# Moving four input loads of a graph kernel from SyncE's DMA queue to ScalarE's

## The chip, the cores and the metric

The kernel runs on one core of one Trainium2 chip. The metric is the device time of one execution in microseconds (us). Every time below is from a profiled execution or from timed runs of the same program.

## The reference

The inputs are node features `x` (1354 x 64, float32), a dense adjacency matrix `adj` (1354 x 1354, float32, a weighted sparse pattern with a full diagonal), two numbers theta, a 64 x 64 weight W and a bias b. Cut to what matters:

```
def _laplacian(A):
    d = jnp.sum(A, axis=-1)
    dinv = 1.0 / jnp.sqrt(d)
    return A * dinv[:, None] * dinv[None, :]

def _poly(A, theta):              # I + t0 A + t1 A A
    t = jax.nn.sigmoid(theta)
    P = jnp.eye(N); seg = P
    for i in range(2):
        seg = seg @ A
        P = P + seg * t[i]
    return P

S = _laplacian(_poly(_laplacian(adj), theta))
rank = jnp.argsort(jnp.argsort(-S, axis=-1), axis=-1)
S = S * (rank < 4)                # the four largest of each row
y = (S @ x) @ W.T + b
return _layernorm(x + y, axis=-1)
```

The heavy part is the product A A of 1354 x 1354 matrices, in a precision close to float32, since it decides which four entries of a row are the largest.

## The kernel before, in words

**Tiles.** The matrix is cut into T = 11 tiles of 128 rows, numbered 0 to 10; the last has 74 rows. One tile, `A[:, t, :]`, is 128 partitions x 1354 float32, 677 KB. All eleven stay in SBUF. The order in which they are worked on is `ORDER` (L40): 0, 1, 2, 3, 4, 5, 6, 10, 7, 8, 9. The first two tiles (`NT = 2`) are loaded in two halves, cut at column 640 (`HALF`). Below, 0L and 0R are the left and right half of tile 0, 1L and 1R those of tile 1.

**What is done with a tile.** Its rows are divided by their sums, and the result is kept as a high float16 part `RH` and a low float16 part `RL`. For tiles 0 and 1, ScalarE sums the left half (`left_sum`, L373 to L376, an ACTIVATE and the read of its accumulator), VectorE the right half (`left_hi`, L530 to L542: L533 sums, L537 joins the two sums, L539 takes the reciprocal, L541 writes the high part of the left half), and ScalarE writes the high part of the right half (`right_hi`, L380). For the other tiles ScalarE sums the whole row (`row_sum`, L362), VectorE takes the reciprocal (L508), and one of them writes the high part: VectorE for tiles 2, 4, 6, 8 (`own_hi`, L513), ScalarE for the rest (`hi_part`, L370). VectorE then writes the low part of every tile (`lo_part`, L519), and GpSimd copies the last columns of `RH` behind the low part (L326 to L328).

**TensorE.** It begins with warm-up matmuls (L759). Then it transposes the blocks of tiles 0 and 1 (`transpose_blocks`, L776); ScalarE (`copy_first`, L385) and VectorE (`fill`, L526) copy the transposes to `RT`. In between it projects x by W (`project`, L801; it needs `xt` and `wt`, the two loads that count on `small_landed`). Output rows of tiles 0 and 1 are then accumulated together over k in `ORDER` as each tile k becomes ready (L831 to L840). The output rows of the other tiles follow, each a sum over all eleven k with up to three products (high x high, high x low, low x high; `product`, L785 to L791). The transposes of tiles 2 to 10 are made by DMA from SyncE (L247 to L259).

**Queues of DMAs.** Loads are issued by two engines. SyncE issues 0L, xt, 1L, 1R, then tiles 2, 3, 4, 5, 6, 10 (in two pieces), 7, 8, 9, then theta and the bias (L233 to L241), and after that the transposes, each behind waits for `lo_ready` and `mixed_ready`. ScalarE issues 0R (L388) and wt (L389) at its start. It then waits for a memset of VectorE and runs one dummy activation (L391), ahead of which the compiler places ScalarE's first table load. Then come `left_sum(0)`, `right_hi(0)`, `copy_first(0)`, the same for tile 1, `row_sum(2)`, and from then on `row_sum` of the next tile ahead of `hi_part` of the current one (L392 to L401). In the profile SyncE's queue is q1 and ScalarE's is q10; "SPq" and "ACTq" in the profile are the two sequencers that issue.

**Order.** All of it is written out by hand; there is no planner. Each tile's landing has its own semaphore, `adj_landed[t]`, for tiles 0 and 1 of the right half alone, and `left_landed[t]` for the left halves.

Of the kernel before, what the change touches and what calls it, by code (L numbers as in the profile page):

```python
# [6 lines left out]
def build_poly_top4_gnn(nc, x, x_t, adj, theta, w_t, b, out):  # L7
# [16 lines left out]
    N, C = x.shape  # L24
    P = 128
# [11 lines left out]
    NT = 2  # L37


    ORDER = [0, 1, 2, 3, 4, 5, 6, T - 1] + list(range(7, T - 1))  # L40
# [20 lines left out]
    HALF = 5 * P  # L61
# [10 lines left out]
    with ctx:  # L72
# [3 lines left out]
        A = sb("A", [P, T, N], fp32)  # L76
# [41 lines left out]
        wt_sb = prod[:, 2, 0:2 * C]  # L118
# [31 lines left out]
        adj_landed = [sem(f"adj_landed{t}") for t in range(T)]  # L150
        small_landed = sem("small_landed")
# [79 lines left out]
        @block.sync  # L231
        def _(sp):
            sp.dma_start(A[:, 0, 0:HALF], adj[0:P, 0:HALF]).then_inc(left_landed[0], 16)  # L233
            sp.dma_start(xt_sb, x_t[:, :]).then_inc(small_landed, 16)
            sp.dma_start(A[:, 1, 0:HALF], adj[P:2 * P, 0:HALF]).then_inc(left_landed[1], 16)
            sp.dma_start(A[:, 1, HALF:N], adj[P:2 * P, HALF:N]).then_inc(adj_landed[1], 16)
            for t in ORDER[NT:]:
                for a, z_ in [(0, P)] if t < T - 1 else [(0, SPLIT), (SPLIT, LAST)]:
                    sp.dma_start(A[a:z_, t, :], adj[t * P + a:t * P + z_, :]).then_inc(adj_landed[t], 16)
            sp.dma_start(th[:, :], theta.partition_broadcast(P)).then_inc(theta_landed, 16)  # L240
            sp.dma_start(b_row[:, :], b.partition_broadcast(P)).then_inc(b_landed, 16)  # L241

            def send_blocks(i):

                sp.wait_ge(lo_ready, at[i])
                sp.wait_ge(mixed_ready, at[i])
                sp.dma_start_transpose(RT[:, SENT:BH + BL, i * P:(i + 1) * P],  # L247
                                       RL[:, i, (SENT - BH) * P:NL]).then_inc(sent_landed[i], 16)

            def transpose_by_dma(i):  # L250

                n = P if i < T - 1 else PITCH - (T - 1) * P
                sp.wait_ge(lo_ready, at[i])
                sp.wait_ge(mixed_ready, at[i])
                if i == T - 1:
                    sp.wait_ge(dup_landed, 48)
                sp.dma_start_transpose(RT[:, 0:BH, i * P:i * P + n],
                                       RH[0:n, i, 0:BH * P]).then_inc(rt_landed[i - NT], 16)
                sp.dma_start_transpose(RT[:, BH:BH + BL, i * P:i * P + n], RL[0:n, i, :]).then_inc(rt_landed[i - NT], 16)  # L259

            def to_every_partition(n, row):

                sp.wait_ge(colt_ready, n + 1)
                for q in range(4):
                    dst = col_dram[n].rearrange("(t q c) -> q t c", q=4, c=32)[q]
                    sp.dma_start(dst, col_t[32 * q:32 * q + T, :]).then_inc(col_stored[n], 16)
                sp.wait_ge(col_stored[n], 64)
                if n == 2:
                    sp.wait_ge(row_free, T)
                sp.dma_start(row[:, :], col_dram[n][0:N].partition_broadcast(P)).then_inc(row_landed[n], 16)  # L270

            def transposed(tiles):

                for i in tiles:
                    sp.wait_ge(rt_landed[i - NT], 32)
                    sp.sem_inc(rt_ready, 1)  # L276

            send_blocks(0)
            send_blocks(1)
            transpose_by_dma(2)  # L280
            transpose_by_dma(3)
            sp.wait_ge(lo_ready, at[T - 1])
            sp.wait_ge(mixed_ready, at[T - 1])
            sp.dma_start(RH[LAST:LAST + DUP, T - 1, :], RH[0:DUP, T - 1, :]).then_inc(dup_landed, 16)
            sp.dma_start(RH[LAST + DUP:P, T - 1, :], RH[DUP:K1, T - 1, :]).then_inc(dup_landed, 16)
            sp.dma_start(RL[LAST:K2, T - 1, 0:N], RH[K1:LAST, T - 1, :]).then_inc(dup_landed, 16)
            transposed([2])
            to_every_partition(0, row_a)
            transposed([3])
            transpose_by_dma(4)  # L290
            transpose_by_dma(T - 1)
            transposed([4])
            for i in range(5, 8):
                transpose_by_dma(i)
            transposed([5, 6])
            to_every_partition(1, row_b)
            sp.wait_ge(y_stored, 32)
            sp.wait_ge(acc_ready, 2)
            sp.dma_start(y_late[:, :, :], y_dram[NE:N, :].rearrange("(b p) c -> p b c", p=P)).then_inc(y_late_landed, 16)
            transposed([7, T - 1])  # L300
            for i in (8, 9):
                transpose_by_dma(i)
            transposed([8, 9])
            to_every_partition(2, row_a)

            sp.dma_start(xres[:, 0:T - 1, :], x[0:(T - 1) * P, :].rearrange("(t p) c -> p t c", p=P)).then_inc(xres_landed, 16)
            sp.dma_start(xres[0:LAST, T - 1, :], x[(T - 1) * P:N, :]).then_inc(xres_landed, 16)
            for q, i in enumerate(SEQ):
                sp.wait_ge(o_ready, q + 1)
                sp.dma_start(out[i * P:i * P + rows(i), :], o[0:rows(i), q % 2, :]).then_inc(o_stored[q % 2], 16)  # L310
            sp.wait_ge(o_stored[0], 16 * (T - T // 2))
            sp.wait_ge(o_stored[1], 16 * (T // 2))
# [45 lines left out]
        def _(act):  # L358
# [14 lines left out]
            def left_sum(t):  # L373
                act.wait_ge(left_landed[t], 16)
                nc.scalar.activation(RH[:, t, 0:HALF], A[:, t, 0:HALF], ACT.Copy, scale=1.0 / S,
                                     accum_out=dS[:, t:t + 1]).then_inc(left_summed, 1)  # L376

            def right_hi(t):
                act.wait_ge(rd_ready, t + 1)
                nc.scalar.activation(RH[:, t, HALF:N], A[:, t, HALF:N], ACT.Copy,  # L380
                                     scale=rdS[:, t:t + 1]).then_inc(hi_right, 1)
# [4 lines left out]
                                     ACT.Copy).then_inc(first_fill, 1)  # L386

            act.dma_start(A[:, 0, HALF:N], adj[0:P, HALF:N]).then_inc(adj_landed[0], 16)  # L388
            act.dma_start(wt_sb, w_t[:, :]).then_inc(small_landed, 16)  # L389
            act.wait_ge(cols_set, 1)  # L390
            nc.scalar.activation(std[:, 0:1], rdS[:, 0:1], ACT.Copy)  # L391
            left_sum(0)  # L392
            right_hi(0)
            copy_first(0)
# [598 lines left out]
```

## Time and profile before

| what | value |
|---|---|
| median of three runs | 218.2 us (217.55 to 218.33) |
| the profiled execution's own time | 217.81 us |
| its span (first to last instruction) | 215.8 us |
| TensorE matmuls busy | 209.9 us, 97% of the span |
| VectorE busy | 163.2 us, 76% |
| GpSimd busy | 82.3 us, 38% |
| ScalarE busy | 51.5 us, 24% |
| granted TensorE clock | 1.0 of full speed throughout |
| chain that ended last | 95% TensorE, 2% DMA, 1% VectorE, 1% ScalarE |
| DMA bytes | 19.57 MB, of which 7.33 MB are the adjacency matrix |

The page cuts the span in 40 slices of 5.4 us. The DMA engines are busy at 0.6 of the first slice and at 0.9 or more of the next four, which is where the adjacency matrix comes in (222, 388, 404, 314 and 221 GB/s); TensorE is at 0.7 in the first slice, 0.8 in the second and at 0.9 or more in every later one but the last. A line of the timeline gives the start, the duration, the engine, the line of the kernel, the operation and, in brackets, how long the engine was idle before it and what released it. A line of DMA issues gives the time from issue to landing last.

### The profile page before, as it was taken

How to read it: one execution, taken by the hardware profiler on the slowest of the kernel's cores; microseconds unless marked ns; L12 is line 12 of the kernel's file. 1: busy time of each engine (PE TensorE's matmuls, PEld its weight loads, DVE VectorE, ACT ScalarE, POOL GpSimd, SP SyncE). 2: the span in 40 equal slices, each digit the busy share in tenths (PEclk: the TensorE clock that was granted, in tenths of full speed). 3: DMA queues.
4: the chain of work that ended last, by engine and by line, in shares of the span. 5: the costliest groups of instructions: out<-in, count | busy, mean ns of one | idle time of the engine just before them, and what ended most of it. 6: DMA issues, size and time to landing. Idle time of an engine off the chain costs nothing.

```text
span 215.8 us, 3695 instructions
## 1 busy us (share of the span) xinstructions
PE 209.9 (97%) x1390; PEld 116.7 (54%) x1390; DVE 163.2 (76%) x288; ACT 51.5 (24%) x68; POOL 82.3 (38%) x108
## 2 busy tenths in 40 slices
PE   7899999999999999999999999999999999999993
PEld 6655555545555555555555555555568655546692
DVE  1897986099924999379999999999149149599984
ACT  4698979040002000002020020110020361100001
POOL 4447996010014000006666484664501502615350
PEclk9999999999999999999999999999999999999999
DMA  6999995999919700330010010100100100100010
GB/s 222 388 404 314 221 232 116 155 190 198 208 36 227 162 0 0 119 77 12 16 21 18 12 26 20 18 18 12 33 0 3 33 10 0 21 13 18 16 32 6
DMA packets 36009, 19.57 MB, mean 91 GB/s; under 512 B 32868, under 2 KB 33096, under 8 KB 35996
## 3 DMA queue, kind: packets, MB, share of 16 engines
q1 hardware_dynamic: 32798, 17.13, 33.8%
q0 software_dynamic: 1408, 1.44, 3.5%
q10 hardware_dynamic: 1790, 0.83, 1.4%
q8 instruction: 7, 0.11, 0.3%
q14 instruction: 6, 0.05, 0.1%
HBM read 11.83 MB, written 0.71 MB: 58 GB/s over the span
## 4 chain that ended last, share of the span: by engine, by line
PE 95%; DMA 2%; DVE 1%; ACT 1%; issue 0%; DVEq 0%
PE acc L788 85%; PE acc L870 4%; DMA A<-adj_dram 2%; PE acc L864 2%; PE tp L776 1%; PE acc L941 1%; PE acc L879 1%; PE acc L948 1%; PE acc L960 1%; ACT RT L385 0%; PE acc L952 0%; DVE RH L533 0%; DVE RH L541 0%; PE acc L801 0%; PE acc L877 0%
## 5 line engine op out<-in xcount | busy, mean ns | idle before, releaser
L788 PE MATMUL acc<-RH,RT 128*128 128x512 f16 (+3 forms) x651 | 143.2, 348 | 0.2 <-ACT RT L385 0.2
L788 PEld LDWEIGHTS acc<-RH,RT 128*128 (+1 forms) x651 | 62.8, 98 | 58.6 <-issue 0.7
L788 PE MATMUL acc<-RL,RT 128*128 128x512 f16 (+4 forms) x341 | 85.5, 347 | 0.0
L353 POOL DMA_INDIRECT row_b<-y_scratch,idx x44 | 50.4, 1145 | 82.2 <-DVE idx L642 69.0
L788 PEld LDWEIGHTS acc<-RL,RT 128*128 (+3 forms) x341 | 33.0, 97 | 30.4
L427 ACT ACTIVATE prod<-acc,t1s 128x1354 f32<-128x1354 f32 x8 | 11.1, 1386 | 56.7 <-PE acc L788 36.5
L619 DVE SCALAR_TENSOR_TENSOR prod<-A,c,prod 128x1354 f32<-128x1354 f32 (+1 forms) x9 | 14.5, 1609 | 13.3 <-ACT prod L427 7.2
L579 DVE SCALAR_TENSOR_TENSOR row_a<-A,row_b 128x1354 bf16<-128x1354 f32 (+1 forms) x11 | 16.5, 1563 | 7.1 <-DMA row_b<-col_scratch 7.1
L635 DVE TENSOR_TENSOR prod<-prod,row_a 128x1354 f32<-128x1354 f32 (+5 forms) x14 | 17.7, 1267 | 5.4 <-DMA row_a<-col_scratch 4.9
L579 DVE SCALAR_TENSOR_TENSOR row_b<-A,row_a 128x1354 bf16<-128x1354 f32 (+1 forms) x11 | 16.5, 1567 | 6.5 <-DMA row_a<-col_scratch 6.5
L519 DVE SCALAR_TENSOR_TENSOR RL<-A,rdS,RH 128x1354 f16<-128x1354 f32 (+1 forms) x11 | 18.2, 1657 | 3.8 <-ACT RH L370 3.3
L446 ACT ACTIVATE std<-mv,eps 128x1 f32<-128x1 f32 (+1 forms) x11 | 3.2, 292 | 60.7 <-DVE mv L665 59.1
L690 DVE MAX8 top<-prod 128x8 f32<-128x1354 f32 (+1 forms) x10 | 15.7, 1571 | 0.3
L642 DVE FIND_INDEX8 idx<-top,prod 128x8 uint32<-128x1354 f32 (+1 forms) x10 | 15.6, 1562 | 0.0
L327 POOL COPY RL<-RH 128x74 f16<-128x74 f16 (+1 forms) x11 | 14.1, 1283 | 0.0
L655 DVE SCALAR_TENSOR_TENSOR row_b<-row_b,wgt 128x64 f32<-128x64 f32 (+1 forms) x40 | 11.3, 283 | 1.1
L362 ACT ACTIVATE RH<-A 128x1354 f16<-128x1354 f32 (+1 forms) x9 | 11.8, 1318 | 0.0
L864 PE MATMUL acc<-RH,RT 128*32 128x512 f16 (+1 forms) x84 | 10.1, 355 | 0.0
L870 PE MATMUL acc<-RH,RT 128*32 128x450 f16 x42 | 10.0, 353 | 0.0
L335 POOL COPY RT<-RT 128x16 f16<-128x16 f16 x20 | 2.8, 198 | 15.7 <-SPq L276 15.7
L326 POOL COPY RL<-RH 128x54 f16<-128x54 f16 (+1 forms) x11 | 4.6, 421 | 10.2 <-ACT RH L380 5.3
L879 PE MATMUL acc<-RL,RT 128*16 128x512 f16 (+3 forms) x33 | 8.1, 353 | 0.0
(124 smaller groups left out, 150.3 us busy)
## 6 DMA issues: line engine op xcount, KB each, us to landing
A<-adj_dram SPq DMA_DIRECT2D x8, 677.0 KB, 11.7
row_a<-col_scratch SPq DMA_DIRECT2D x2, 677.0 KB, 5.1
row_b<-y_scratch,idx POOLq DMA_INDIRECT x44, 2.5
row_b<-col_scratch SPq DMA_DIRECT2D x1, 677.0 KB, 4.7
A<-adj_dram SPq DMA_DIRECT2D x2, 320.0 KB, 4.6
prod<-xt_dram SPq DMA_DIRECT2D x1, 384.0 KB, 4.5
A<-adj_dram ACTq DMA_DIRECT2D x1, 357.0 KB, 4.0
A<-adj_dram SPq DMA_DIRECT2D x1, 357.0 KB, 5.8
```

Source lines behind the costliest of these rows:

```text
L327: nc.gpsimd.tensor_copy(RL[0:m, t, N + K1:N + P], RH[0:m, t, c:N])
L353: pool.indirect_dma_start(z[0:P, q % 2, k, :], None, y_dram[:, :], bass.IndirectOffsetOnAxis(ap=idx[0:P, q % 2, k:k + 1], axis=0)).then_in ...
L362: nc.scalar.activation(RH[0:m, t, :], A[0:m, t, :], ACT.Copy, scale=1.0 / S, accum_out=dS[0:m, t:t + 1]).then_inc(sums_ready, 1)
L519: nc.vector.scalar_tensor_tensor(out=RL[0:m, t, 0:N], in0=A[0:m, t, :], scalar=rdS[0:m, t:t + 1], in1=RH[0:m, t, :], op0=ALU.mult, op1=ALU ...
L579: nc.vector.scalar_tensor_tensor(out=halves[0:m, h, :], in0=A[0:m, t, :], scalar=1.0, in1=row[0:m, :], op0=ALU.mult, op1=ALU.mult, accum_o ...
L619: then(nc.vector.scalar_tensor_tensor(out=prod[0:m, s, :], in0=A[0:m, i, :], scalar=c0[0:m, i:i + 1], in1=prod[0:m, s, :], op0=ALU.mult, o ...
L635: then(nc.vector.tensor_tensor(place, place, row_a[0:m, a:z_], ALU.mult))
L642: nc.vector.max_index(idx[0:m, q % 2, :], top[0:m, :], prod[0:m, s, :]).then_inc(picked, 1)
L690: then(nc.vector.max(top[0:m, :], prod[0:m, q % SLOTS, :]))
L788: last = nc.tensor.matmul(acc[0:m, place, to:to + z_ - a], RT[0:rows_k, block_k, bass.ds(i * P, m)], moving[0:rows_k, k, a:z_], start=k == ...
L864: nc.tensor.matmul(acc[r * STRIP:(r + 1) * STRIP, 0, a:z_], RT[0:rows_k, block_k, at_row:at_row + STRIP], moving[0:rows_k, k, a:z_], start ...
L870: return nc.tensor.matmul(acc[3 * STRIP:4 * STRIP, 0, r * BANK:r * BANK + SIDE], RT[0:rows_k, block_k, at_row:at_row + STRIP], moving[0:ro ...
```

## The change

Three loads move from SyncE to ScalarE: 1R, tile 2 and tile 4. On ScalarE the load of wt, which stood ahead of the dummy activation, now stands behind it in program order, and the three moved loads stand behind wt. SyncE issues 0L, xt, 1L, then tiles 3, 5, 6, 10, 7, 8, 9, theta and the bias. Semaphores, sizes and readers are as they were, and no engine's computation changes. The new line has `[3, 5, 6, *ORDER[ORDER.index(6) + 1:]]`, which is 3, 5, 6, 10, 7, 8, 9.

```diff
@@ -233,8 +233,7 @@
             sp.dma_start(A[:, 0, 0:HALF], adj[0:P, 0:HALF]).then_inc(left_landed[0], 16)
             sp.dma_start(xt_sb, x_t[:, :]).then_inc(small_landed, 16)
             sp.dma_start(A[:, 1, 0:HALF], adj[P:2 * P, 0:HALF]).then_inc(left_landed[1], 16)
-            sp.dma_start(A[:, 1, HALF:N], adj[P:2 * P, HALF:N]).then_inc(adj_landed[1], 16)
-            for t in ORDER[NT:]:
+            for t in [3, 5, 6, *ORDER[ORDER.index(6) + 1:]]:
                 for a, z_ in [(0, P)] if t < T - 1 else [(0, SPLIT), (SPLIT, LAST)]:
                     sp.dma_start(A[a:z_, t, :], adj[t * P + a:t * P + z_, :]).then_inc(adj_landed[t], 16)
             sp.dma_start(th[:, :], theta.partition_broadcast(P)).then_inc(theta_landed, 16)
@@ -386,9 +385,12 @@
                                      ACT.Copy).then_inc(first_fill, 1)
 
             act.dma_start(A[:, 0, HALF:N], adj[0:P, HALF:N]).then_inc(adj_landed[0], 16)
-            act.dma_start(wt_sb, w_t[:, :]).then_inc(small_landed, 16)
             act.wait_ge(cols_set, 1)
             nc.scalar.activation(std[:, 0:1], rdS[:, 0:1], ACT.Copy)
+            act.dma_start(wt_sb, w_t[:, :]).then_inc(small_landed, 16)
+            act.dma_start(A[:, 1, HALF:N], adj[P:2 * P, HALF:N]).then_inc(adj_landed[1], 16)
+            for t in (2, 4):
+                act.dma_start(A[:, t, :], adj[t * P:(t + 1) * P, :]).then_inc(adj_landed[t], 16)
             left_sum(0)
             right_hi(0)
             copy_first(0)
```

## Rows read from the trace of the kernel before

**Rows 1.** The chain of waits in order of time: start us, us, what.
```profile
0.73 4.04 DMA A<-adj_dram
...
4.88 0.60 DVE RH L533
...
13.60 144.30 PE acc L788 x753
```

**Rows 2.** The timeline of the head, ScalarE and one line of VectorE.
```profile
1.20 0.44 ACTq L389 DMA_DIRECT2D prod<-wt_dram  x1
...
1.67 1.28 ACT L391 ACT_TABLE_LOAD   x1 [1.67 <-PEq L979]
...
2.96 0.20 ACT L391 ACTIVATE std<-rdS 128x1 f32<-128x1 f32 x1
...
4.60 0.74 ACT L375 ACTIVATE RH<-A 128x640 f16<-128x640 f32 x1 [1.44 <-DMA A<-adj_dram]
...
5.24 0.19 ACT L375 ACTIVATION_READ_ACCUMULATOR RH<-A 128x1 f32 x1
...
5.83 0.16 DVE L537 SCALAR_TENSOR_TENSOR dS<-twice,dS 128x1 f32<-128x1 f32 x1
```

**Rows 3.** The timeline of ScalarE and its issues, 33 to 36 us.
```profile
33.47 0.39 ACTq L414 DMA_DIRECT2D y_scratch<-prod  x1
...
33.90 0.94 ACTq L416 DMA_DIRECT2D y_scratch<-prod  x1
34.99 1.28 ACT L408 ACT_TABLE_LOAD   x1
```

**Rows 4.** DMA issues: KB, us from issue to landing (wt, 1R, tile 2).
```profile
prod<-wt_dram ACTq DMA_DIRECT2D x1, 64.0 KB, 4.9
...
A<-adj_dram SPq DMA_DIRECT2D x1, 357.0 KB, 5.8
...
A<-adj_dram SPq DMA_DIRECT2D x1, 677.0 KB, 7.2
```

**Rows 5.** The timeline where tile 1 comes in.
```profile
7.35 1.11 PE L801 MATMUL acc<-prod 128*128 128x128 f32 x8
...
8.78 0.93 DVE L533 SCALAR_TENSOR_TENSOR RH<-A 128x714 f16<-128x714 f32 x1
...
10.14 0.55 DVE L541 TENSOR_SCALAR RH<-A,rdS 128x640 f16<-128x640 f32 x1
...
10.22 0.66 PE L801 MATMUL acc<-prod 128*128 128x128 f32 x4
```

**Rows 6.** Two stretches: busy PE, PEld, DVE, ACT, POOL; clock, DMA share, GB/s.
```profile
9.00:15.00 6.00, 6.00 (x51) 3.88 (x49) 5.86 (x11) 4.72 (x8) 2.89 (x5) 1.00 1.02 416
16.00:18.50 2.50, 2.50 (x15) 1.25 (x14) 1.20 (x3) 1.75 (x3) 1.31 (x2) 1.00 1.00 206
```

**Rows 7.** DMA queues in 2.6 to 4.6 us: packets, MB, share.
```profile
q1 hardware_dynamic: 156, 0.39, 53.7%
q10 hardware_dynamic: 154, 0.34, 43.3%
```

**Rows 8.** The timeline of SyncE's issues: 1R, then tiles 2 to 9.
```profile
2.11 0.43 SPq L236 DMA_DIRECT2D A<-adj_dram  x1
2.58 5.51 SPq L239 DMA_DIRECT2D A<-adj_dram  x10
```

**Rows 9.** The timeline where tiles 2 to 4 are taken up.
```profile
12.38 1.32 ACT L362 ACTIVATE RH<-A 128x1354 f16<-128x1354 f32 x1
...
15.01 1.32 ACT L362 ACTIVATE RH<-A 128x1354 f16<-128x1354 f32 x1
...
15.39 1.68 DVE L519 SCALAR_TENSOR_TENSOR RL<-A,rdS,RH 128x1354 f16<-128x1354 f32 x1
...
16.30 1.89 PE L788 MATMUL acc<-RH,RT 128*128 128x512 f16 x9
...
17.18 1.42 ACT L370 ACTIVATE RH<-A,rdS 128x1354 f16<-128x1354 f32 x1 [0.75 <-DVE rdS L508]
```

## The prediction

> **What bounds the kernel now.** I read the page first (busy shares, the slices), then the chain of waits, then the timeline of the first 20 us engine by engine, then the DMA issues of that stretch one at a time. The chain begins with the right half of adjacency tile 0 landing, 4.04 us after its issue at 0.73; VectorE takes it up at 4.88; from 13.60 us on TensorE's own matmuls are one unbroken piece of 144.30 us, and TensorE also makes nearly all of what follows [rows 1]. So the kernel is TensorE behind a head of 13.6 us. After the head, nothing that another engine or a DMA does counts unless it comes so late that TensorE has to stop for it. Inside the head and just behind it, what counts is whether a load lands after the instruction that reads it could have started. The change touches only loads and their issue, so the question is one of margins.
>
> **What the change moves.** Six pieces: (a) ScalarE's table load loses the wt issue ahead of it; (b) wt is issued behind table load and dummy activation; (c) ScalarE's stream gets three more issues (1R, tile 2, tile 4) ahead of its first sum; (d) 1R's landing; (e) tiles 2 and 4 landing; (f) everything left on SyncE. ("1L", "1R": left and right half of tile 1.)
>
> (a) The wt issue starts at 1.20 and takes 0.44, and the table load follows at 1.67 [rows 2]. Without it the table load starts about 0.47 earlier, at 1.20. What it lets go earlier is the activation at 2.96, and then the first sum, which starts at 4.60 after 1.44 us of waiting for a DMA [rows 2]. So it is worth 0: that landing is late next.
>
> (b), (c) There are four issues (wt, 1R, 2, 4) where there was one. Two readings are possible. Near 33 us ScalarE issues the y store (L414) at 33.47 while the table load of L408, earlier in program order, starts only at 34.99 [rows 3]: the queue that issues runs ahead of the engine's own work. Then the four issues stand at about 1.25, 1.7, 2.2 and 2.65, beside the table load, and cost nothing. If instead they wait for the activation to end, they start at 1.20 + 1.28 + 0.20 = 2.70 (with gaps) and, at the 0.47 from issue to issue that the first ones show (1.20 to 1.67), end at 4.58, still ahead of 4.60. If that cover went, there is more: the first sum ends at 5.24 + 0.19 = 5.43 and its reader L537 starts at 5.83 [rows 2], 0.40 us of slack. I take 0. The bounds: 0 below (the landing at 4.60 excludes a gain), and above the slowest issue I find on ScalarE, 0.94 us (L416) [rows 3]: 2.70 + 4 x 0.94 = 6.46, + 0.83 for the sum = 7.29, less 5.83 = 1.46 us late.
>
> wt itself: it landed at 1.20 + 4.9 = 6.10 although issued early [rows 4], because it stood behind 0R in ScalarE's queue, which landed at 4.77 [rows 1]. Issued at 2.70 it has 2 us until that queue is free for it; its landing stays near 6.1, at worst 2.70 + 4.9 = 7.6. TensorE reads it first at 7.35 [rows 5]. I take 0; the worst case costs about 0.25.
>
> (d) This is the tightest. The 16 DMA engines are full and move 416 GB/s [rows 6]: 677 KB (a whole tile, 0.693 MB) takes 1.67 us, the 357 KB of a right half 0.88, the 320 KB of a left half 0.79. Two queues that both have work get packet for packet the same: in 2.6 to 4.6 us SyncE's queue (q1) moved 156 packets and ScalarE's (q10) 154 [rows 7]. A packet here is a row of a tile, so a right half going beside a whole tile moves its 357 KB while 677 KB go by. Now 1R was issued at 2.11 and landed 5.8 later, at 7.91 [rows 4, 8]. After the change it follows wt in ScalarE's queue, so it begins at 5.8 (wt's landing less about 0.3 of tail). Some five eighths of its rows go beside rows of 1L and three eighths beside rows of tile 3: 0.88 + 5/8 x 0.79 + 3/8 x 1.67 = 2.0, so it ends at 7.8 and lands at 8.1. The bounds are all rows beside 1L (0.88 + 0.79: lands 7.8) and all beside tile 3 (0.88 + 1.67: lands 8.65). The reader L533 starts at 8.78, with no idle ahead of it [rows 5]: VectorE is busy with the low part of tile 0 until then. All three are in time, by 0.1 to 1.0 us. If the cover were gone, a landing d after 8.78 would shift VectorE by d, and with it L541 (10.14 + 0.55 = 10.69), for which TensorE's next transposes wait; TensorE itself is busy with the projection until 10.22 + 0.66 = 10.88 [rows 5]. So d costs d - 0.2. 1L becomes some 0.5 us later than now, but ScalarE reads it only after its copy, at 8.47.
>
> (e) Tile 2 landed at 2.58 + 7.2 = 9.78 [rows 4, 8]. Now it follows 1R on ScalarE's queue from 7.8 on and goes row for row beside a whole tile: 2 x 1.67 = 3.3, ends 11.1, lands 11.4 (bounds 11.1 to 12.0). Its reader, the row sum, starts at 12.38, behind a copy of ScalarE's own [rows 9]. Behind that lies more: TensorE reaches tile 2 at 16.30 + 6 of 9 matmuls (6/9 x 1.73, nine at the pace of the row) = 17.4, and the low part it waits for ends at 15.39 + 1.68 = 17.07 [rows 9]. So tile 2 has 0.9 us, and 0.3 more before TensorE stops. Tile 4 ends 3.3 after tile 2, at 14.4, and lands at 14.8 (bounds 14.5 to 15.3); its row sum starts at 15.01, and behind it ScalarE idles 0.75 until 17.18 [rows 9]. So even 15.3 costs nothing. Tiles 3 and 5, now interleaved with these, land about when they did or sooner. 0 for all.
>
> (f) By 15 us the same bytes have been moved as before, since the engines were full before and are full now; tile 6 and all later ones, theta, bias and the transposes behind them come when they came. SyncE's queue has three issues less, but its next step (L247, at 10.06) waits for GpSimd's copies, not for its own issues. 0.
>
> **The sum.** 0 + 0 + 0 + 0 + 0 + 0 = 0. The profiled execution has a span of 215.8 and a time of 217.81, 0.2% under the median of 218.2; the change of 0 is put on the median: 218.2 us.
>
> **The rivals.**
> - *Slower: ScalarE is held up by its own issues.* The four issues wait for the table load and go slowly, and the first sum of tile 0 becomes the late one in place of the landing at 4.60. It decides from (5.83 - 0.83 - 2.70) / 4 = 0.575 us an issue. SyncE's ten issues at L239 take 5.51 us together, 0.55 each [rows 8], just under it; L416's 0.94 is over it. At 0.94 it costs 1.46 us, all on the chain: 219.7. Against it: L414, issued ahead of L408's table load. 6%.
> - *Slower: the table load is followed by a drain that the issues wait for.* The activation starts at 2.96, the load's own end (1.67 + 1.28) [rows 2], so the trace shows no drain here, and the sum goes by that: 0. I give a hidden one 1%, anywhere up to the 1.46 us above. The Trainium skill, "ScalarE: Activation LUTs", section "What ACT_TABLE_LOAD costs", puts a switch to another set at the load of 1283 ns and a drain of about 1380 ns; by it, an estimate, issues behind both would end near 5.96, the first sum would be 0.96 us late, and the time 219.2. On the load the trace agrees (1.28), on the drain it does not.
> - *Slower: a queue loses turns, or the DMA engines are slow just then.* If ScalarE's queue lost one whole-tile turn (1.67), 1R would land at 9.8, 1.0 after 8.78: 219.0. A stretch as that of 16 to 18.5 us, where the engines were full but moved only 206 GB/s [rows 6], would do the same if it fell on 6 to 8.5: also about 219.0 to 219.3. Against the first speak 156 and 154 packets; the second needs bad luck. 5%.
> - *Faster: the head gets shorter.* 0R, first in its queue, would have to land sooner. Nothing ahead of it is taken away, and even then 0L's landing at 4.60 holds ScalarE: at most 0.28 us (4.88 to 4.60), 217.9, which can't be told from no change. More than that would need an effect that I don't see. 5% for more than 0.5%.
> - *The change doesn't do what it says*: the loads go out before the table load ends, not behind it. I hold this to be likely (over half), and it is inside the forecast, since the time is the same either way.
>
> **How the numbers follow.** Forecast "nothing moves": 83%. About 0.5% (1.1 us) is what a measurement of this kernel can tell from no change. Faster by more: 5%. Within: 83%. Slower: 6% + 1% + 5%, that is 12%. The three runs of before reach from 217.55 to 218.33, so the low end is 217.5. The high end takes in the 1.0 us of a late 1R: 219.2. The 219.7 of the first rival is left out.
>
> **What would show it.** The chain of waits still begins with a 4.0 us DMA and has its unbroken piece of TensorE start at about 13.6. ScalarE's table load starts near 1.2, its first sum at 4.6. L533's second run at 8.8 and ScalarE's first whole-tile sum at 12.4 wait for no DMA. Landings: 1R near 8.1, tile 2 near 11.4, tile 4 near 14.8. Wrong, if TensorE is idle before the transposes at 10.8 or between 13.6 and 25, or if the waits have a DMA of A ahead of L533 (second), L362 or L375 (second) with more than 0.2 us.

## The result, and the profile after

The changed kernel takes 218.34 us (median of 15 runs, 217.62 to 218.84), the kernel before 217.69 us (15 runs beside it). The ratio is 1.0022, with a 95% interval of 1.0012 to 1.0031. The prediction was "no change", 218.2 us. The time lies in its range and within the 0.5% that it called no change, but with 15 runs a side the interval leaves 1.000 out: the change costs about half a microsecond (0.22% of 217.69). The forecast of no movement missed that, and the rest of this document looks for it.

The chain of waits of the kernel after (start us, us, what), beside [rows 1]:

```profile
0.73 4.08 DMA A<-adj_dram
...
4.92 0.60 DVE RH L535
...
13.69 144.30 PE acc L790 x753
```

The shape is as forecast. TensorE's unbroken piece is 144.30 us long in both and starts 0.09 us later; the span grew from 215.8 to 215.9 us. The timeline of the head of the kernel after, to compare with [rows 2, 5, 9]:

```profile
1.19 1.28 ACT L389 ACT_TABLE_LOAD   x1 [1.19 <-PEq L981]
1.26 0.38 ACTq L390 DMA_DIRECT2D prod<-wt_dram  x1
...
1.66 0.45 ACTq L391 DMA_DIRECT2D A<-adj_dram  x1
...
2.15 0.45 ACTq L393 DMA_DIRECT2D A<-adj_dram  x1
...
2.63 0.94 ACTq L393 DMA_DIRECT2D A<-adj_dram  x1
4.64 0.74 ACT L374 ACTIVATE RH<-A 128x640 f16<-128x640 f32 x1 [1.95 <-DMA A<-adj_dram]
...
8.81 0.93 DVE L535 SCALAR_TENSOR_TENSOR RH<-A 128x714 f16<-128x714 f32 x1
...
12.48 1.32 ACT L361 ACTIVATE RH<-A 128x1354 f16<-128x1354 f32 x1
...
15.65 1.33 ACT L361 ACTIVATE RH<-A 128x1354 f16<-128x1354 f32 x1 [0.45 <-DMA A<-adj_dram]
```

The four issues go out beside the table load (1.19 to 2.47), not behind it. Then the landings, from the DMA issues of the kernel after (KB, us from issue to landing; 1R, tile 2, tile 4), beside [rows 4]:

```profile
A<-adj_dram ACTq DMA_DIRECT2D x1, 357.0 KB, 7.1
...
A<-adj_dram ACTq DMA_DIRECT2D x1, 677.0 KB, 10.1
...
A<-adj_dram ACTq DMA_DIRECT2D x1, 677.0 KB, 13.0
```

1R lands at 1.66 + 7.1 = 8.8 (forecast 8.1, bounds to 8.65), tile 2 at 12.25 (11.4, to 12.0), tile 4 at 15.6 (14.8, to 15.3). All three are 0.7 to 0.9 us later than worked out and outside their bounds. The trace also keeps the time of each of the sixteen increments by which a load counts on its semaphore; the load has landed with the last. I read them as the ends of sixteen shares, one for each DMA engine; the trace doesn't name the engine. In this execution the fifteenth came at 8.04, 11.41 and 14.73 us, within 0.1 us of the forecast landings, and the sixteenth 0.75, 0.84 and 0.89 us behind it. So what was late was a single share on ScalarE's queue (by its steady lag probably the same one for all three loads), while on SyncE's queue the last increment of tiles 3 and 5 came within 0.02 us of the fifteenth.

In this one execution 1R still comes just as VectorE takes it up at 8.81, so nothing waits for it, and only tile 4 is waited for (0.45 us at 15.65, of which nothing reaches TensorE). One profile thus doesn't show the loss; the runs and the profiles of the experiments do.

### The profile page after: what moved, and what is told of

The parts are those of the page before. It is cut to its first block, busy times and chain, and to the rows that moved or that the text cites. A ratio compares the mean times of both kernels' runs of the same rounds, so it can differ in the third digit from the quotient of the medians.

```text
span 215.9 us, 3695 instructions
## 1 busy us (share of the span) xinstructions
PE 210.2 (97%) x1390; PEld 117.2 (54%) x1390; DVE 163.3 (76%) x288; ACT 51.6 (24%) x68; POOL 82.7 (38%) x108
## 4 chain that ended last, share of the span: by engine, by line
PE 95%; DMA 2%; DVE 1%; ACT 1%; issue 0%; DVEq 0%
PE acc L790 85%; PE acc L872 4%; DMA A<-adj_dram 2%; PE acc L866 2%; PE tp L778 1%; PE acc L943 1%; PE acc L881 1%; PE acc L950 1%; PE acc L962 1%; ACT RT L384 0%; PE acc L954 0%; DVE RH L535 0%; DVE RH L543 0%; PE acc L803 0%; PE acc L879 0%
## 5 line engine op out<-in xcount | busy, mean ns | idle before, releaser
L692 DVE MAX8 top<-prod 128x8 f32<-128x1354 f32 (+1 forms) x10 | 15.7, 1571 | 0.3
L644 DVE FIND_INDEX8 idx<-top,prod 128x8 uint32<-128x1354 f32 (+1 forms) x10 | 15.6, 1562 | 0.0
L657 DVE SCALAR_TENSOR_TENSOR row_b<-row_b,wgt 128x64 f32<-128x64 f32 (+1 forms) x40 | 11.4, 285 | 1.1
## 6 DMA issues: line engine op xcount, KB each, us to landing
A<-adj_dram SPq DMA_DIRECT2D x6, 677.0 KB, 14.8
```

Source lines behind the costliest of these rows:

```text
L644: nc.vector.max_index(idx[0:m, q % 2, :], top[0:m, :], prod[0:m, s, :]).then_inc(picked, 1)
L692: then(nc.vector.max(top[0:m, :], prod[0:m, q % SLOTS, :]))
```

## The experiments

The theories: **R**, 1R lands after VectorE is free for it; **S**, tiles 2 and 4 on ScalarE's queue are what costs (e1 to e3 were expected with R and S together, as **L**); **W**, moving wt behind the dummy activation costs; **N**, there is nothing but measurement. Each result has the ratio to the kernel before on the same chip with its 95% interval. "Head end" is where the piece of 144.30 us starts in the one profiled execution; "span" is that execution's; "median span" is that of all runs of the row, to be read against the kernel before on the same chip, 215.6 (e0 to e7) or 215.5 (e9 to e11). e5 and e8, where TensorE or ScalarE waits much longer, are told in the text.

| kernel | 1R lands | wait for it | head end | span | median span | ratio |
|---|---|---|---|---|---|---|
| before (first profile) | 7.9 | 0 | 13.60 | 215.8 | | |
| after (first profile) | 8.8 | 0 | 13.69 | 215.9 | 216.1 | 1.0022 (1.0012 to 1.0031) |
| e0 before again | 8.2 | 0 | 13.52 | 215.8 | 215.5 | 1.001 (0.999 to 1.003) |
| e1 change again | 9.0 | 0.58 | 13.80 | 216.0 | 216.2 | 1.0017 (1.0003 to 1.0031) |
| e2 wt alone | 8.6 | 0.19 | 13.43 | 215.7 | 215.6 | 1.0000 (0.9985 to 1.0016) |
| e3 loads alone | 8.8 | 0.35 | 13.64 | 215.9 | 216.2 | 1.0033 (1.0017 to 1.0050) |
| e4 1R and wt alone | 9.5 | 1.14 | 14.36 | 216.6 | 216.2 | 1.0015 (1.0000 to 1.0030) |
| e6 1R ahead of wt | 6.7 | 0 | 13.82 | 216.1 | 216.25 | 1.0017 (1.0002 to 1.0032) |
| e7 the change, 1R ahead of wt | 6.9 | 0 | 14.16 | 216.4 | 216.2 | 1.0012 (0.9996 to 1.0028) |
| e9 1R and wt exchanged | 6.7 | 0 | 13.20 | 215.4 | 215.5 | 0.9984 (0.9969 to 0.9999) |
| e10 44 warm-up matmuls | 8.5 | 0.20 | 13.36 | 215.6 | 215.5 | 0.9991 (0.9978 to 1.0004) |
| e11 both | 6.6 | 0 | 13.23 | 215.5 | 215.5 | 0.9998 (0.9983 to 1.0014) |

In every row, span less head end is 202.2 or 202.3 us: whatever these edits do to the span, they do ahead of 13 to 14 us. That speaks against S already, since TensorE first needs tiles 2 and 4 behind the head.

**e0, the kernel before against itself.** 

> The kernel before, unchanged, as a candidate against itself: it measures what the comparison calls a difference when there is none. All theories: ratio 1.000, interval within 0.999 to 1.001. If it comes out at 1.002, the +0.22% of the change is not told apart from the measurement.

1.001 (0.999 to 1.003): a single comparison of 12 runs can't tell 0.2% for sure. The execution's time scatters more than its span. By spans the kernel before has a median of 215.6 us (35 runs, 215.4 to 216.0), and the e1 runs one of 216.2 (12 runs, 215.7 to 216.3): 0.6 us more. The chain of e0 doesn't begin with a DMA, as that of [rows 1] does, but with TensorE's own 48 warm-up matmuls:

```profile
1.58 5.32 PE acc L759 x48
...
13.52 144.30 PE acc L788 x753
```

The first transposes start behind them at 6.70, though VectorE had written their input by 6.33. Where TensorE is late in this way, VectorE's work on tile 1, and so 1R, has a few tenths of room.

**e1, the change again.** 

> The changed kernel once more. Theory L (loads: 1R, tile 2 or tile 4 lands too late in some executions) and theory W (the moved wt issue) both: ratio 1.002 (1.001 to 1.003), span some 0.1 to 0.8 us above before. Theory N (measurement only): 1.000.

1.0017: it repeats, N falls. This profile has the wait that the first one lacked. Its chain of waits:

```profile
1.66 7.32 DMA A<-adj_dram
...
9.00 0.58 DVE RH L535
...
10.34 0.56 DVE RH L543
...
10.95 0.68 PE tp L778 x8
...
13.80 2.29 PE acc L790 x12
```

The chain no longer begins with 0R but with the issue of 1R at 1.66: the load lands at 8.98, VectorE takes it up at 9.00, and TensorE's transposes wait for VectorE's result until 10.95. The timeline has the waits:

```profile
4.44 0.90 DVE L535 SCALAR_TENSOR_TENSOR RH<-A 128x714 f16<-128x714 f32 x1 [3.33 <-DMA A<-adj_dram]
...
9.00 0.90 DVE L535 SCALAR_TENSOR_TENSOR RH<-A 128x714 f16<-128x714 f32 x1 [0.58 <-DMA A<-adj_dram]
...
10.95 0.68 PE L778 MATMUL tp<-ident,RH 128*128 128x128 f16 x8 [0.29 <-DVE RH L543]
```

Of 0.58 us of lateness 0.29 reach TensorE. The first line matters as much as the second. Here 0R was taken up at 4.44, not at 4.88 [rows 1]: in the two first profiles 0R landed at 4.8 us, in all the twelve profiles of the experiments at 4.3 to 4.4. Everything of VectorE's behind it moves up by the same 0.4, so it is free for 1R at 8.3 to 8.5, not at 8.78.

**e2, wt alone** (the kernel before with this edit):

```diff
-            act.dma_start(wt_sb, w_t[:, :]).then_inc(small_landed, 16)
             act.wait_ge(cols_set, 1)
             nc.scalar.activation(std[:, 0:1], rdS[:, 0:1], ACT.Copy)
+            act.dma_start(wt_sb, w_t[:, :]).then_inc(small_landed, 16)
```

> Only wt moves behind the dummy activation; 1R, tiles 2 and 4 stay on SyncE. Theory W: 1.002. Theory L: 1.000, table load at 1.2, wt landing near 6.1, first sum at 4.6.

1.0000, spans as before (median 215.6): W falls. wt landed at about 5.7, and its new place cost nothing, as steps (a) and (b) said. But 1R, still on SyncE's queue, landed at 8.6 here and was waited for: the kernel before has no margin either in such an execution.

**e3, the loads alone** (the changed kernel with wt back ahead of `act.wait_ge(cols_set, 1)`). 

> 1R, tile 2 and tile 4 on ScalarE's queue, wt issued ahead of the table load as before. Theory L: 1.002, with 1R landing within some tenths of 8.8 us or tile 4 after 15.0. Theory W: 1.000.

1.0033, median span 216.2. VectorE waits 0.35 us for 1R. e2 and e3 together leave the three moved loads.

**e4, 1R and wt alone** (the changed kernel without the loop over tiles 2 and 4 on ScalarE, SyncE's loop again over `ORDER[NT:]`). 

> Only 1R (and wt behind the dummy activation) on ScalarE's queue; tiles 2 and 4 stay on SyncE in their old order. Theory R (1R is late): the whole loss stays, span +0.5 us over before, ratio 1.002 to 1.003, 1R landing at 8.7 to 9.0 and VectorE waiting for it. Theory S (tile 2 or tile 4 is late): ratio 1.000.

1.0015, with an interval that just touches 1; the median span is 216.2 against 215.6 of before, as large a loss as that of the whole change. So 1R is enough, and the spans show nothing that tiles 2 and 4 add. This profile shows the longest wait. It is not the typical execution: its span of 216.6 is the longest of the twelve (215.6 to 216.6).

```profile
9.56 0.90 DVE L533 SCALAR_TENSOR_TENSOR RH<-A 128x714 f16<-128x714 f32 x1 [1.14 <-DMA A<-adj_dram]
...
11.51 0.68 PE L776 MATMUL tp<-ident,RH 128*128 128x128 f16 x8 [0.86 <-DVE RH L541]
```

Since 1R is the only load left on ScalarE's queue behind wt here, its rows can be counted. The DMA queues of e4 in the stretches 6 to 7, 7 to 8, 8 to 8.5 and 8.5 to 9 us (packets, MB, share of the engines; q10 is ScalarE's queue, semaphore writes are among the packets):

```profile
q10 hardware_dynamic: 62, 0.17, 44.7%
q10 hardware_dynamic: 41, 0.10, 25.8%
q10 hardware_dynamic: 8, 0.01, 9.4%
q10 hardware_dynamic: 7, 0.01, 6.0%
```

The bulk has been moved by 8.0, about as step (d) worked out (7.8). The landing is at 9.5 (8.7 to 9.0 was expected): it is the last few rows, 0.02 MB of 0.37, that take the other 1.5 us. The records of the single packets and of the sixteen increments say where the time goes, and that the shares of a load end apart on SyncE's queue too (1R; us from the start):

| kernel | 1R's queue | first increment | last row ends | last increment: landed |
|---|---|---|---|---|
| before | SyncE | 7.18 | 7.55 | 7.90 |
| e0 | SyncE | 7.00 | 7.88 | 8.25 |
| e2 | SyncE | 7.20 | 8.30 | 8.61 |
| e10 | SyncE | 7.06 | 8.22 | 8.54 |
| after | ScalarE | 7.34 | 8.15 | 8.79 |
| e1 | ScalarE | 7.25 | 8.41 | 8.97 |
| e3 | ScalarE | 7.37 | 8.08 | 8.82 |
| e4 | ScalarE | 7.20 | 9.01 | 9.54 |

The sixteen shares of one load end 0.7 to 1.5 us apart with 1R on SyncE's queue, while ScalarE's is empty, and 1.4 to 2.3 us apart with 1R behind wt on ScalarE's. Where 1R goes early on ScalarE's queue, as in e6, e7, e9 and e11 below, they end only 0.6 to 1.0 us apart. In the table, it takes 0.3 to 0.4 us from the last row's end to the landing on SyncE's queue and 0.5 to 0.7 on ScalarE's. The profile of [rows 4], from which the margin was read, has the earliest landing and the smallest spread of this table.

**e5, tiles 2 and 4 late** (the changed kernel with 1R back on SyncE and, on ScalarE, after `right_hi(0)`, these lines; the rest of the edit is left out here):

```diff
+            act.wait_ge(rd_ready, 1)
+            for t in (2, 4):
+                act.dma_start(A[:, t, :], adj[t * P:(t + 1) * P, :]).then_inc(adj_landed[t], 16)
```

> 1R back on SyncE behind 1L; tiles 2 and 4 on ScalarE's queue, but issued only once the reciprocal of tile 0 is there (about 6.2 us), so that their rows don't stand beside those of 1R. Theory R: ratio 1.000, span as before, 1R landing near 8.2, even if tile 4 lands after 15 us and ScalarE waits some tenths for it. Theory S: the loss of 0.5 us stays or grows, since tiles 2 and 4 land later still.

1.0084 (1.0058 to 1.0109). It didn't tell R from S. 1R was in time (8.3), and the transposes of tile 1 started at 10.36, 0.4 us earlier than in e0; but the issues at 5.76 made tile 2 land late (its row sum waits 1.56 us, to 13.66) and tile 4 at 18.3 (1.96 us more). TensorE then stops twice in the timeline of e5:

```profile
18.10 0.74 PE L791 MATMUL acc<-RH,RT 128*128 128x512 f16 x3 [0.88 <-DVE RL L522]
...
22.95 0.74 PE L791 MATMUL acc<-RH,RT 128*128 128x512 f16 x3 [1.24 <-DVE RL L522]
```

0.88 + 1.24 = 2.1 us is most of the loss (the median span is 217.85, 2.25 above that of before). It is what S would look like if it were true, and no other profile of these has a stop of TensorE behind the head. It also gives the margin: tile 4 may land at 15.7 for nothing (e1, e3), but not at 18.3.

**e6, 1R first** (the kernel before with 1R taken from SyncE and issued on ScalarE between 0R and wt). 

> The kernel before with one issue moved: 1R on ScalarE's queue directly behind 0R, ahead of wt; tiles all on SyncE. 1R then has no turns of wt ahead of it. Theory R: 1R lands near 6.4, wt near 6.9 (TensorE reads it at about 7.2), span as before or 0.1 to 0.2 us less, ratio 0.999 to 1.000. Theory Q (a load of A is slow on ScalarE's queue, wherever it stands there): 1R after 8 us, ratio 1.002.

1.0017, a miss. 1R landed early (6.7), so a load of A is not slow on ScalarE's queue as such, and Q falls. But wt, now behind 1R, landed at 7.9, not 6.9, and the projection waited. The loss is clear by the spans: 216.0 to 216.4 us in all twelve runs, against 215.3 to 215.9 of before. The projection's line of e6's timeline:

```profile
7.95 1.16 PE L801 MATMUL acc<-prod 128*128 128x128 f32 x8 [0.86 <-DMA prod<-wt_dram]
```

The wait moved from VectorE to TensorE. **e7, the change with 1R and wt exchanged in order on ScalarE**, does the same with tiles 2 and 4 there too. 

> The changed kernel with two issues exchanged: ScalarE's queue holds 0R, 1R, wt, tile 2, tile 4. Theory R: the loss goes, ratio 1.000 (0.999 to 1.001), 1R near 6.5, although tiles 2 and 4 are still on ScalarE's queue and tile 4 still lands at 15 to 15.7. If wt then lands after 7.3, up to 0.3 us come back through the projection. Theory S: ratio 1.002.

1.0012, the projection starts at 8.29 after a wait of 1.19 us (its row: `[1.19 <-DMA prod<-wt_dram]`), median span 216.2, that of e6 within 0.05. So the expectation of R was wrong in size here, and e6 and e7 are, after e4 and the change, the second pair in which tiles 2 and 4 on ScalarE's queue make no difference to the median span: for the change as it stands, S has nothing left but e5's self-made delay.

**e8, wt on SyncE** (the changed kernel with wt taken from ScalarE and issued on SyncE behind xt). 

> The changed kernel with wt on SyncE's queue behind xt: ScalarE's queue holds 0R, 1R, tile 2, tile 4, and no small load. Theory R: 1R lands near 6.9 and wt before 7.1, so neither is waited for, and the loss goes although tiles 2 and 4 are on ScalarE's queue: median span 215.5 to 215.7, ratio 1.000. Theory S (tiles 2 and 4 on ScalarE's queue cost the 0.5 us themselves): span 216.2, ratio 1.002.

1.0106 (1.0077 to 1.0136), the largest loss, and expected by neither theory. Queues of e8 in the stretch 6 to 9 us (packets, MB, share):

```profile
q10 hardware_dynamic: 186, 0.88, 71.5%
q1 hardware_dynamic: 203, 0.33, 29.3%
```

ScalarE's queue is mostly at tile 2 and then tile 4, with rows of 5416 bytes; SyncE's is mostly at wt (512) and 1L (2560). The packets are nearly equal in number, so the queue with short rows gets 0.33 of 1.21 MB. wt lands at 8.5, and 1L, a 320 KB load issued at 2.11, at 11.0:

```profile
8.60 1.16 PE L803 MATMUL acc<-prod 128*128 128x128 f32 x8 [1.40 <-DMA prod<-wt_dram]
...
11.05 0.74 ACT L375 ACTIVATE RH<-A 128x640 f16<-128x640 f32 x1 [2.79 <-DMA A<-adj_dram]
```

An urgent load in short rows, put beside a whole tile on the other queue, pays a long row for each of its own. Here tiles 2 and 4 on ScalarE's queue do cost: e9, which follows, has 1R and wt as e8 has them, with the tiles all on SyncE behind 1L, and its median span is 2.5 us shorter (215.5 against 218.0, same chip). The change has the same sharing in it, as step (d) priced it (1R beside 1L and tile 3). How much of the change's own half microsecond is this, and how much is the spread of the shares, no experiment separates.

**e9, 1R and wt exchanged** (the kernel before, 1R on ScalarE directly behind 0R, wt on SyncE behind xt; all tiles on SyncE behind 1L):

```diff
+            sp.dma_start(wt_sb, w_t[:, :]).then_inc(small_landed, 16)          # behind xt
-            sp.dma_start(A[:, 1, HALF:N], adj[P:2 * P, HALF:N]).then_inc(adj_landed[1], 16)
-            act.dma_start(wt_sb, w_t[:, :]).then_inc(small_landed, 16)
+            act.dma_start(A[:, 1, HALF:N], adj[P:2 * P, HALF:N]).then_inc(adj_landed[1], 16)
```

> The kernel before with 1R and wt exchanged: 1R on ScalarE's queue behind 0R, wt on SyncE's behind xt. 1R lands near 6.9, wt before 7.0, and no load is waited for after 5 us. Theory R: span as before or up to 0.1 us less (215.5), since 1R was waited for 0 to 0.2 us in the kernel before. Ratio 0.999 to 1.000.

0.9984 (0.9969 to 0.9999). Before ScalarE's queue is empty, each queue holds only urgent loads, and no whole tile stands beside one: wt lands at 6.8, 1R at 6.7, 1L at 7.8. Nothing is waited for. The chain of e9:

```profile
13.20 144.30 PE acc L788 x753
```

It is the only kernel with an interval that lies under 1. But its median span is 215.5, the same as that of before on that chip, so I don't call it more than "not slower".

**e10, 44 warm-up matmuls** instead of 48 (`WARM_UP = 11` in the kernel before) and **e11, both.** 

> The kernel before with 44 instead of 48 warm-up matmuls. In the executions where 0R lands near 4.4, TensorE starts its first transposes at 6.6 to 6.7 though their input is ready at 6.35: the warm-up is in the way by 0.3 us. If that is what bounds the head, the span falls 0.1 to 0.3 us to 215.3 to 215.5, as far as 1R allows it (VectorE takes it up at 8.35 at the earliest). If TensorE's next steps are set by VectorE, nothing.

 

> e9 and e10 together. With 1R early and the warm-up out of the way, the head is set by 0R's landing, VectorE and TensorE's own work alone: span 215.2 to 215.4, ratio 0.998 to 0.999. If 1R was never late in the kernel before, no better than e10.

0.9991 (0.9978 to 1.0004) and 0.9998 (0.9983 to 1.0014). In e10 the first transposes wait 0.32 us for VectorE at 6.34: the warm-up is out of the way, and then VectorE waits 0.20 us for 1R, so little is left. In e11 the head ends at 13.23, no better than e9's 13.20. The median spans are 215.5 in both and in the kernel before; the forecast of 0.1 to 0.3 us isn't borne out. With 1R on SyncE's queue, too, it is then at the edge or just behind it (8.5 in e10, 8.6 in e2).

## Why the prediction was right or wrong

- **What bounds the kernel**: right. The piece is 144.30 us in both, and what the change did to the span lies ahead of it. That the chain begins with 0R's landing does not hold in every execution: in e0, the same kernel, and in e2 and e9 it begins with the warm-up matmuls.
- **(a), (b), (c)**: right. The issues ran ahead beside the table load; e2, with wt moved alone, is at 1.0000. The rival in which ScalarE is held up by its own issues falls: they went out beside the table load, and though the last did take 0.94 us (2.63 to 3.57), the slowest that was reckoned with, it ended a microsecond ahead of the sum at 4.64.
- **(d)**: here the prediction failed, in two terms of the margin between 1R's landing and its reader, which it had at 0.1 to 1.0 us in hand and the experiments at 0.35 to 1.14 late (e1, e3, e4). First, the reader's time. "L533 starts at 8.78" was read from one execution in which 0R had landed at 4.77; in the twelve later ones it landed at 4.3 to 4.4 and VectorE was ready at 8.3 to 8.5. The slack was 0.3 to 0.4 us smaller than read. I took a start that depends on another DMA's landing for a fixed number. Second, 1R's landing. The working has all rows moved by 7.8 and 0.3 us from there to the landing, 8.1. In the first profile after, the last row ended at 8.15 and the landing took 0.64 more: 8.79. So either half was too short by some 0.35 us; in e1 it was 8.41 and 0.56, in e4 9.01 and 0.53. The sum treats the sixteen shares as one stream at 416 GB/s that ends all at once, and they end 1.4 to 2.3 us apart. (It also has 1R begin at 5.8; its first row went at 5.18. And 1L, which it had in time for ScalarE at 8.47, landed at 8.67 in e1 and was waited for 0.35 us, but 1R came later still.) Both ends of my bounds were too low. In e1 the landing at 8.98 met a reader that was ready at 8.42, of which TensorE's own work covered 0.29; in e4 it covered 0.28 of 1.14, in e3 0.08 of 0.35. The step's cover of 0.2 was about right, and the lateness was missed. The heads of the profiles differ by less than the runs do: 13.69 and 13.80 for the change against 13.60, 13.52 and 13.43, 0.1 to 0.4 us, where the median spans differ by 0.5 to 0.6. A profile shows one execution of a dozen, and the typical one of the change was not caught.
- **(e)**: right in effect, wrong in size, by the same late share: tile 2 at 12.25 and tile 4 at 15.6, outside the bounds, and still free, as e4 beside the change shows. "Even 15.3 costs nothing" holds up to 15.7 by e1 and e3, where ScalarE waits 0.40 and 0.58 us for tile 4 and TensorE doesn't. One reading is off by a tenth: the row of [rows 9] has nine matmuls in 1.89 us, not 1.73.
- **(f)**: right. Nothing behind 14 us moved TensorE.
- **The rival that came nearest** is "a queue loses turns", to which I gave part of 5% and 1.0 us. Over all engines no turn was lost (q1 134 packets, q10 129 in 6 to 8 us of the changed kernel). But the packets aren't recorded engine by engine, and in the first profile after one share of ScalarE's queue, and none of SyncE's, was 0.75 to 0.89 us late for all three loads. Whether that one lost turns is open.
- **Luck** had its part in the time: 218.34 lies near the forecast of 218.2, but that was put on a median of three runs of the kernel before, and with fifteen that median is 217.69.
- **The drain behind a table load**, which the Trainium skill, "ScalarE: Activation LUTs", section "What ACT_TABLE_LOAD costs", puts at about 1380 ns, is not seen here either: in the changed kernel the load ends at 2.47 and the activation starts at 2.48.

Open: why the sixteen shares of a load end so far apart, which of them lag, and why 1R's shares ended further apart on ScalarE's queue than on SyncE's. Open as well is why 0R landed 0.4 us later in the first two profiles than in all others; they were taken apart from the experiments.

## What to carry to other kernels

In this kernel two busy DMA queues got the same number of packets, row for row, whatever the rows' length, so a small load beside a big one paid a big row for each of its own (e8, 1.1%). What worked, though it gained nothing that the spans show, was to put only urgent loads on both queues at once and to start the bulk behind the last of them (e9). A margin of some tenths between a landing and its reader, read from one execution, is no margin: 1R of the kernel before landed at 7.9 to 8.6 in four profiles of it and of e2 and e10. Take several executions, and ask on which other landing the reader's own start depends. When the time of a change is in question by 0.2%, spans tell more than times: here the spans of the kernel before lay within 0.6 us of each other and the median span showed the loss of 0.6 us in e1, e3 and e4 alike.

## What the runs showed of the hardware that I had not expected

- A load lands when the slowest of its sixteen shares does, and they end far apart: 0.7 to 1.5 us for 1R on SyncE's queue with the other queue empty, 1.4 to 2.3 us behind wt on ScalarE's with both busy.
- From the last row of 1R to its landing it is 0.3 to 0.4 us in the first case and 0.5 to 0.7 us in the second; in e4 the last 0.02 MB and the landing took 1.5 us.
- A load of 64 KB can take 6.9 us and one of 320 KB 8.9 us from issue to landing (e8) while the engines move 404 GB/s, by what stands beside them. In e9 the same two loads take 5.2 and 5.7.
- ScalarE's sequencer issues DMAs while its table load runs (1.26 to 3.57 beside 1.19 to 2.47), so "behind the table load" in the program is not behind it in time.
